# A transformer decoder layer on one core: order of the reciprocals, the turned inverse sums and the last values copy at the end of self-attention

**Profile.** One profiled execution on the slowest core, in us unless ns is written; L12 is line 12 of the kernel. 1 busy time (PEld: TensorE's weight loads), 2 busy tenths in 40 slices (PEclk: granted clock), 3 DMA queues, 4 the chain that ended last, 5 costly groups with the idle time before them and its releaser, 6 DMA issues. The chain is left out here.

```text
span 2670.4 us, 37760 instructions
## 1 busy us (share of the span) xinstructions
PE 2355.7 (88%) x12440; PEld 1263.5 (47%) x12440; DVE 1870.6 (70%) x5466; ACT 1185.9 (44%) x3230; POOL 1122.6 (42%) x1084
## 2 busy tenths in 40 slices
PE   7899999999999999999777799898989898897777
PEld 3455564555655556555554344444444344443322
DVE  3477676776768667677554896878878787878555
ACT  1447365573745737466351343343334333433322
POOL 2121111211112111121001676777777777777775
PEclk9899999999999999999878899999999999999999
DMA  5000101001010010100202998999999999999998
GB/s 179 8 24 8 37 2 30 16 8 38 1 45 1 8 38 1 45 1 22 93 1 85 372 391 335 399 401 418 395 416 397 410 409 399 400 395 395 407 416 355
DMA packets 161362, 520.73 MB, mean 195 GB/s; under 512 B 17168, under 2 KB 27408, under 8 KB 161168
## 3 DMA queue, kind: packets, MB, share of 16 engines
q0 software_dynamic: 129024, 469.82, 44.3%
q1 hardware_dynamic: 30560, 46.98, 5.3%
q10 hardware_dynamic: 1584, 1.52, 0.2%
HBM read 507.71 MB, written 10.55 MB: 194 GB/s over the span
## 5 line engine op out<-in xcount | busy, mean ns | idle before, releaser
L1593 POOL DMA_INDIRECT e_rows<-in_experts,e_idx x896 | 888.2, 991 | 340.9 <-issue 287.7
L1650 PE MATMUL e_ps_out<-e_rows,e_diag 128*128 128x512 f32 x1792 | 843.5, 617 | 145.3 <-ACT e_diag L1917 145.1
L1811 DVE CUSTOM_DVE_ANT_0 e_rows<-e_rows,xn_all 128x512 f32<-128x512 f32 x896 | 567.8, 689 | 232.0 <-DMA e_rows<-in_experts,e_idx 231.8
L1650 PEld LDWEIGHTS e_ps_out<-e_rows,e_diag 128*128 128x128 f32 x1792 | 343.8, 197 | 594.3 <-issue 428.5
L1917 ACT ACTIVATE e_diag<-ident_f,e_weight 128x128 f32<-128x128 f32 x896 | 286.2, 390 | 313.1 <-DVE e_weight L1822 297.6
L984 DVE SCALAR_TENSOR_TENSOR ring<-ps_s,mask 112x750 f32<-112x750 f32 x256 | 232.8, 936 | 152.7 <-PE ps_s L557 115.2
L1170 ACT ACTIVATE ring<-ring,neg_max 112x750 f32<-112x750 f32 x256 | 233.4, 914 | 165.3 <-DVE neg_max L994 165.3
L568 PE MATMUL ps_t<-ident,ring 112*125 112x112 f32 x1536 | 233.6, 290 | 47.9 <-ACT prob_t L1188 36.5
L568 PEld LDWEIGHTS ps_t<-ident,ring 112*125 112x125 f32 x1536 | 199.7, 196 | 122.9 <-ACT ring L1170 61.7
L1912 ACT ACTIVATE e_active<-e_hidden 128x4 f32<-128x4 f32 x224 | 45.9, 205 | 456.4 <-DVE e_hidden L1811 456.2
L1188 ACT COPY prob_t<-ps_t 125x336 f32<-125x336 f32 x512 | 200.1, 440 | 95.6 <-PE ps_t L568 95.4
(11 more groups left out here) (186 smaller groups left out, 2850.4 us busy)
## 6 DMA issues: line engine op xcount, KB each, us to landing
e_rows<-in_experts,e_idx POOLq DMA_INDIRECT x896, 6.2
xn_t<-in_ctx_t SPq DMA_DIRECT2D x8, 1500.0 KB, 6.5
w_in<-in_ffn_wq SPq DMA_DIRECT2D x16, 256.0 KB, 6.2
acc<-in_x SPq DMA_DIRECT2D x8, 448.0 KB, 5.0
x_dram<-x SPq DMA_DIRECT2D x8, 448.0 KB, 3.1
acc<-x_dram SPq DMA_DIRECT2D x7, 512.0 KB, 6.1
out<-acc SPq DMA_DIRECT2D x14, 256.0 KB, 5.9
x2n_dram<-ring SPq DMA_DIRECT2D x7, 448.0 KB, 3.3
```

Source lines behind the costliest of these rows:

```text
L1593: pool.indirect_dma_start(rows[:, v % RING, k, :], None, table[:, :], bass.IndirectOffsetOnAxis(ap=idx[:, e:e + 1], axis=0))\
L1650: mm = nc.tensor.matmul(ps_out[t % 2][:], diag[:, HU * (v % ND) + k, :], rows[:, v % RING, k, D:], start=(s == 0 and k == 0), stop=(s == S ...
L1811: last = nc.vector.tensor_tensor_reduce(down, down, xn_all[:, t, :], 1.0, 0.0, ALU.mult, ALU.add, hidden[:, b, k:k + 1])
```

**Timings so far.**

| What | Value |
|---|---|
| measured, median of 3 (range) | 2667.64 us (2662.12 to 3053.95) |
| profiled execution: own time, span | 2672.23 us, 2670.4 us |
| TensorE busy (matmul) | 2355.7 us, 88% |
| VectorE busy | 1870.6 us, 70% |
| ScalarE busy | 1185.9 us, 44% |
| GpSimd busy | 1122.6 us, 42% |
| granted TensorE clock, mean | 0.963 |
| query products (line 649): first and last start | 138.0 us, 1296.6 us |
| waits before the query products for the copy of line 739 | 36.9 us, 16 records (matmul and weight load counted apart) |
| idle of VectorE before the first shift of round 3, fourth batch (588.17 us) | 0.81 us |
| idle of VectorE before the first shift of round 5, fourth batch (598.39 us) | 0.56 us |

**Computes.**

```python
q, k = rotary(split(x_ln @ qkv_w.T))
# heads 0..5
softmax(q @ k.T / sqrt(32) + causal) @ v
# heads 6..9
inner = q @ k.T - tq * tk.T
dis = sqrt(1 / curv) * arccosh(maximum(-curv * inner, 1 + 1e-7))
softmax(1 / (1e-6 + dis) + causal) @ v
# heads 10..15
softmax(qn @ kn.T * sqrt(32) + causal) @ v
x = x + y @ proj_w.T + proj_b
x = x + cross_attention(layernorm(x), ctx)      # 750 context rows
x = x + product_key_experts(layernorm(x))       # top 8 of 16384 experts, 8 heads
```

**Change tried.** Four things move; no operation is added or taken away.

- Reciprocals: they stand at units 10, 14, 18, 22, 26, 30 before (one in each of rounds 2 to 7) and at 10, 12, 14, 18, 20, 22 after (one, two, one, two in rounds 2 to 5). VectorE shifts all eight hyperbolic units in round 6, ahead of that round's values copy; round 7 has none.
- Inverse sums: they are turned between the weighings of rounds 6 and 7 instead of after both, into banks 1 and 2 instead of 2 and 3; the projections go into banks 0 and 3 instead of 0 and 1, and the copy of the last keys (from bank 3) is awaited before the second projection. ScalarE copies these keys out later, between the outputs of rounds 6 and 7.
- Scaling of the head outputs: the first half of the rows waits for the output of round 6 only, the second for that of round 7.
- Last values: in the tail they are copied out behind the copies of the turned rows instead of ahead of them.

```diff
--- before.py
+++ after.py
@@ -75,7 +75,8 @@
 AHEAD_TILES = (B - 1) * S // P // 2 * 2
 NRING, NSELF = 6, 12
 ROOT_AT, LN_AT = 0, 4
-RECIP_AT = {10: 0, 14: 1, 18: 2, 22: 4, 26: 3, 30: 5}
+RECIP_AT = {10: 0, 12: 1, 14: 2, 18: 4, 20: 3, 22: 5}
+LAST_ROUND = N_SDOT // 4
 
 
 FRONT_PE = {(0, 1): [("qkv_half", 0)], (0, 3): [("qkv_rest", 0), ("qkv", 1)], (1, 1): [("qkv", 2)], (2, 0): [("qkv", 3)],
@@ -288,9 +289,11 @@
 
             return ps_o[HD * i:HD * (i + 1), 0:TT]
 
+        proj_out = (bank[0], bank[3])
+
         def spread_out(k, t):
 
-            return ((bank[2], bank[3]), ps_t)[k][t]
+            return ((bank[1], bank[2]), ps_t)[k][t]
 
         def cross_unit(u):
 
@@ -627,14 +630,16 @@
                         if s == 1 and prev is not None:
                             pe.wait_ge(act_ready.sem, act_ready.at(prev, 3 * NT))
                         self_turn(b, s - 1)
+                    if s == NQ + 1:
+                        spread_sums(b, 0)
                     if s >= 2:
                         self_weigh(b, s - 2, prev)
-                pe.wait_ge(k_ready.sem, k_ready.at(b, 2 * KC))
-                spread_sums(b, 0)
                 for t in range(NT):
+                    if t == 1:
+                        pe.wait_ge(k_ready.sem, k_ready.at(b, 2 * KC))
                     pe.wait_ge(act_ready.sem, act_ready.at(b, t + 1))
                     for kc in range(KC):
-                        project(bank[t], w_proj, t, kc)
+                        project(proj_out[t], w_proj, t, kc)
                 values_group(b, NC - 1, prev, range(KC - 1))
                 for t in range(NT):
                     pe.wait_ge(xn_ready.sem, xn_ready.at(b, NT + t + 1))
@@ -839,9 +844,9 @@
             def outputs(b, k):
 
                 done, heads = ((so_ready, q_s), (co_ready, q_t))[k]
-                dve.wait_ge(done.sem, done.at(b, NQ))
                 for t in range(NT):
                     cols = slice(t * TT, (t + 1) * TT)
+                    dve.wait_ge(done.sem, done.at(b, NQ - 1 + t))
                     dve.wait_ge(inv_spread_done.sem, inv_spread_done.at(b, NT * k + t + 1))
                     nc.vector.tensor_tensor(act_t[:, :, cols], heads[:, 0:KC, cols],
                                             spread_out(k, t)[:, 0:KC * TT].rearrange("p (c n) -> p c n", c=KC),
@@ -937,7 +942,7 @@
                 if prev is not None:
                     outputs(prev, 1)
                 for s in range(1, NQ + 1):
-                    for u in range(max(4 * s, 8), min(4 * s + 4, NU)):
+                    for u in range(max(4 * s, 8), 4 * s + 4) if s < LAST_ROUND else range(4 * s, NU) if s == LAST_ROUND else ():
                         if u in RECIP_AT:
                             i = RECIP_AT[u]
                             if i == 0:
@@ -956,16 +961,16 @@
                 dve.wait_ge(x2_stored.sem, x2_stored.at(b, 16))
                 for t in range(NT):
                     dve.wait_ge(proj_done.sem, proj_done.at(b, t + 1))
-                    nc.vector.tensor_tensor(x1[:, t, :], bank[t][0:TT, :], x_b[:, t, :], ALU.add)\
+                    nc.vector.tensor_tensor(x1[:, t, :], proj_out[t][0:TT, :], x_b[:, t, :], ALU.add)\
                         .then_inc(x1_ready.sem, 1)
                     nc.vector.drain()
                     row_stats(b, x1, (t,))
                 for t in range(NT):
                     dve.wait_ge(rstd_ready.sem, rstd_ready.at(b, 2 + t))
                     normed(x1, t)
-                values_out(b, NC - 1)
                 for t in range(NT):
                     act_out(b, t, ps_t[t], act_tr, act_ready)
+                values_out(b, NC - 1)
 
             def queries_out(b, c):
 
@@ -1153,11 +1158,10 @@
                         self_turned(b, s - 1)
                     if s >= 2:
                         self_out(b, s - 2)
-                    if s == NQ - 1:
-                        keys_out(b, 7)
                 self_turned(b, NQ - 1)
-                for s in (NQ - 2, NQ - 1):
-                    self_out(b, s)
+                self_out(b, NQ - 2)
+                keys_out(b, 7)
+                self_out(b, NQ - 1)
                 for c in range(0, KC, 2):
                     act.wait_ge(q2_done.sem, q2_done.at(b, c + 1))
                     nc.scalar.activation(q_t[:, c, :], bank[c][:, 0:S], ACT.Identity, bias=bq[:, c:c + 1])\
```

**After the run.** New time over old: 0.9878, so faster.

The kernel after takes 2631.76 us (median) against 2664.88 us: ratio 0.9878, 95% interval 0.9862 to 0.9895. Each of the two medians is over four executions of which one was slow (9741.26 and 3053.95 us), and the ratio is that of the fast ones. Measured once more beside other kernels it was 2625.84 us against 2662.88 us, ratio 0.9855 (0.9832 to 0.9878).

A forecast was written before the change was run, and what follows sets the result against it. Each batch's self-attention was taken to end on a chain through TensorE. Gains of 1.8 us (tail) and 0.6 us (rounds) make 2.4 us a batch, times 8 is 19 us: 2648 us, range 2634 to 2662.

The forecast's parts named there:

- The wait in the tail: End of self-attention: query products wait 1.84 us for copies of the turned rows; removing it gains about 1.8 us a batch.
- The rounds: End of the rounds: TensorE's idle 2.1 us goes, about 1.5 us is lost earlier; net gain 0.6 us a batch.
- The loss: Rounds 3 to 5: two more reciprocals delay the values copy about 2 us, costing TensorE about 1.5 us a batch.
- The strongest way to end slower: VectorE delays every values group, TensorE loses 3.5 us a batch, a cross-stage wait takes half the tail's gain: about 2672 us.

**Why the prediction fell short.**

The forecast was 2648 us: 1.8 us a batch for a wait of TensorE in the tail, 0.6 us in the rounds, nothing else, 19 us in all. The measured gain was 33 us, and 37 us when measured again. Its main cause is the tail's order: with the last values copied behind the turned rows and nothing else changed, the kernel took 2639.86 us against 2664.79 us, 25 us less. About 16 us of these are the wait itself, and most of the rest is TensorE's clock.

The sizes below come from the traces of the two kernels, each batch cut at the start of the scores of round 3, of the projection and of the query products, and at their end. By these marks the eight batches gained 33.8 us: 16 in the wait, about 8 in the rounds, and some 10 from the clock.

- **The wait in the tail: right, slightly small.** It was put at 1.8 us a batch, 14 us in all, from its row. From the projection to the query products a batch without a clock fall took 13.95 us before and 11.95 us after: 2.00 us, 16 us over eight batches. The difference is overlap: the first query product now starts before the product ahead of it has ended.
- **The clock: left out of the sum.** This is the step that failed most. The prediction took the products behind the wait at the length they would have anyway. But the query products took up to 8.0 us instead of 6.32 us: in the fourth batch the granted clock over them was 0.50 from 630.5 to 633.6 us, after a stretch in which TensorE was busy for 2.22 of 4.46 us. Of batches 2 to 7, five had a fall before (four of them over the query products), none after. That gave 6.8 us in the query products, about 2 us in the projections and 1 us in the rounds. The Trainium skill, TensorE: Matmul & The Clock Gate, What's actually happening, says that the clock is set by how busy the engine has been of late, and that it is either 1.2 or 2.4 GHz. The trace agrees with the two levels (its stretches show 0.50 within a fall and 1.00 outside) and shows the falls behind stretches with idle time. That products behind the wait ran at half the clock could have been read from the trace of the kernel before.
- **The rounds: right way, and half the size.** The forecast took all 2.1 us of TensorE's waits at the end of the rounds as gained and 1.5 us as lost, since VectorE does two more reciprocals in rounds 3 to 5: 0.6 us a batch. In the fourth batch 2.01 us were gained (one wait keeps 0.25 us) and 1.18 us lost: the values group of round 6 started 15.72 us behind the scores of round 3 before, and 16.90 us after. In the second batch only 0.88 us were lost. Over eight batches the rounds fell from 235.9 to 227.1 us, 8.8 us instead of 5, of which about 1 us is the clock's. The loss was oversized: the values copy that the group waits for was put 2 us later, and came 1.6 us later in the fourth batch (its end 16.85 us behind the same mark instead of 15.23 us).
- **Which part of the change gives the rounds their gain: not told apart in the forecast.** The inverse sums turned between the last two weighings, with their banks, the split scaling and the later key copy but nothing else, brought a batch from 29.24 to 28.05 us between round 3 and the projection, the whole gain (2654.31 against 2663.05 us). The reciprocals and early shifts alone left it at 29.3 us (2660.17 us): they take 0.8 us off the wait ahead of the last turn and lose it again where the values groups wait for VectorE. Without them, the inverse sums and the tail's order took 2627.35 us against 2663.73 us, as much as the whole change gives.
- **The strongest way to end slower didn't occur.** It feared that VectorE would hold every values group, 3.5 us a batch, and that the cross stage would take part of the gain back. The end of the query products to the next round 3 took 113.3 us in both kernels.

What is shown of the clock: four dummy products put into the wait of the tail of the kernel before, at the same start of the query products, kept the clock up over them. But four batches had a fall at the end of the rounds instead (two had one there before), and the time was 2661.41 against 2664.79 us, no gain clear of noise. In the kernel after with the tail's order put back, whose waits at the end of the rounds are cut to 0.25 us, the clock fell over the query products in three batches (2654.14 against 2664.79 us); with the same four products put in, it fell in no batch from 2 to 7, and the kernel took 2647.72 us against 2662.88 us. So idle time in either place can bring it down. The transfer of the context, which also starts behind the wait, isn't the cause: it runs over the query products in the kernels without falls too. Four kernels have the tail's wait removed or filled and the inverse sums turned early, and their six profiles show no fall in batches 2 to 7; the six kernels with only one of the two edits or with neither show one to five batches with a fall.

What stays open: why the kernel with only the tail's order changed, which has the same waits at the end of its rounds as the one with the filled wait, had a fall in one batch and not in four. Both patterns came again in a second profile, so they hang on the timing of the batch, but by what rule no run here shows. The number of falls in a kernel not yet run can therefore not be told from its waits alone.

**What to carry to other kernels.**

Price a gap on TensorE by the gap and by what runs behind it: read the granted clock of the stretch behind each gap before summing, for with the tail's order changed alone 16 us of waits brought some 9 us more. Take this second part as a possible gain and not a sure one, since a fall can come at another gap instead. Put the copy that the next product waits for ahead of the one that nothing waits for yet. Work of an off-path engine belongs in the round where nobody waits for it: two of the six reciprocals were free in round 6 and cost about 0.9 us a batch in rounds 3 and 5. So the kernel with the shortest rounds keeps them at their old units and shifts all eight hyperbolic units in round 6 (27.23 against 28.11 us from round 3 to the projection; 2620.98 against 2625.84 us, intervals overlapping).

**What was not expected of the hardware.**

- A wait of 1.84 us, with 0.4 us of idle time shortly ahead of it, was followed in four of six batches by a fall of the granted clock to its lower level, which made 6.32 us of products up to 8.0 us long; in the other two the same wait had no fall behind it.
- Keeping TensorE busy through that wait did not remove the falls: they came instead 17 to 19 us ahead of the query products, behind other idle time (four batches). Only with that idle time cut too did they go.
- The falls come in the same batches in two profiles of one kernel (one batch and one batch, four and four), and their number changes with the place of one copy (five batches before, one with the tail's order changed).
